# Eleven of sixteen shared-expert steps placed between attention and the expert blocks

### Which function is being tuned?

```python
def _L0_ffn_ref(x, shared_gate, shared_up, shared_down, gate_w, up_w, down_w, router_w, routing_bias):
    ...
    shared = jnp.einsum('bsi,hi->bsh', jax.nn.silu(jnp.einsum('bsh,ih->bsi', x, shared_gate)) * jnp.einsum('bsh,ih->bsi', x, shared_up), shared_down)
    logits = jnp.einsum('bsh,eh->bse', x, router_w) + routing_bias
    probs = jax.nn.sigmoid(logits)
    scores, indices = jax.lax.top_k(probs, TOP_K)
    scores = scores / jnp.sum(scores, axis=-1, keepdims=True)
    ...
    g = jax.nn.silu(jnp.einsum('th,ehi->tei', xf, gate_w))
    u = jnp.einsum('th,ehi->tei', xf, up_w)
    combined = jnp.einsum('tei,eih,te->th', g * u, down_w, w)
    return shared + combined.reshape(b, s, h)
...
x = x + ga * _L0_attn_ref(h, ...)
h = _layernorm(x, axis=-1) * (1 + cb) + sb
x = x + gb * _L0_ffn_ref(h, ...)
```

### What does the change do?

Steps 0 to 10 of the shared expert are issued after the last attention output and before the first expert block, in a fixed order between the instructions of the last two routing rounds; steps 11 to 15 stay at the end. A step's result no longer stays in PSUM until `combine`: ScalarE copies it over the step's own input in `h_all`, and `combine` reads it there. The last round gets its own index tile and scatters from `new_rows`, so it needs no copied rows, and GpSimd takes the exponentials of both rounds ahead of their scatters. The table of blocks is made right after the last round's places. Tokens are numbered so that a partition's four tokens of a step lie side by side in the expert results, and the load of a step reads 4 KB per partition in one piece. A branch for extreme growth (not taken with these inputs) redoes the eleven steps. The diff is cut to its core:

```diff
+EARLY = 11
 BLOCKS = TOP * TOKENS // BLOCK + E - 1
 REGION = TOKENS + STEP
...
-            sp.wait_ge(s_dn, BLOCKS)
+            sp.wait_ge(s_dn, EARLY + BLOCKS)
...
                 sp.dma_start(y_in[:, u, :, :, :], y_steps[ds(j * STEP, STEP), :, :].rearrange(
-                    "(n p) k d -> p n k d", p=P)).then_inc(s_yin[u], 16)
+                    "(p n) k d -> p n k d", n=ST)).then_inc(s_yin[u], 16)
...
-            def scatter_rows(k, padded, count, parts):
+            def scatter_rows(k, padded, count, parts, places=dest, rows=token_rows):
 
                 alone(padded, count)
                 alone(s_e0, k)
                 alone(s_dest, k)
                 for m in parts:
-                    g.indirect_dma_start(rows_dram, bass.IndirectOffsetOnAxis(ap=dest[:, m:m + 1], axis=0),
-                                         token_rows[:, m % PT, :], None, bounds_check=ROWS - 1,
+                    g.indirect_dma_start(rows_dram, bass.IndirectOffsetOnAxis(ap=places[:, m:m + 1], axis=0),
+                                         rows[:, m % PT, :], None, bounds_check=ROWS - 1,
                                          oob_is_err=False).then_inc(s_sc, 16)
...
-            for n in range(PT):
-                logits_exp(ROUNDS - 1, n)
             update_x(B - 1)
+            logits_exp(ROUNDS - 1, 0)
             inverse_std2(ROUNDS)
+            logits_exp(ROUNDS - 1, 1)
             for u in range(2):
                 h_rows(B - 2 + u, ROUNDS - 1, u, ROUNDS)
-            scatter_rows(ROUNDS - 1, s_fill, ROUNDS * 16 - 16, range(TOP * PT))
+            for n in range(2, PT):
+                logits_exp(ROUNDS - 1, n)
             for n in range(PT):
                 logits_exp(ROUNDS, n)
-            scatter_rows(ROUNDS, s_fill, ROUNDS * 16, range(TOP * PT))
+            scatter_rows(ROUNDS - 1, s_fill, ROUNDS * 16 - 16, range(TOP * PT))
+            scatter_rows(ROUNDS, s_fill, ROUNDS * 16, range(TOP * PT), last_dest, new_rows)
...
+            def write_last_first_expert():
+                sc.wait_ge(s_hr, ROUNDS * 2)
+                sc.wait_ge(s_pick, ROUNDS)
+                a.activation(new_rows[:, :, D + 1], top_f[:, :, 0], ACT.Copy).then_inc(s_e0, 1)
+
+            def sh_high(j, u):
+                if j >= 2:
+                    sc.wait_ge(s_u, item(j) * 2 - 2)
+                a.activation(sh_hi[u], h_all[:, ds(j * STEP, STEP)], ACT.Copy).then_inc(s_ehh, 1)
+
+            def sh_silu(j, i):
+                sc.wait_ge(s_g, item(j) * 2 + i + 1)
+                a.activation(silu[:, i, :], SH_GU[i][0][:, :], ACT.Silu).then_inc(s_silu, 1)
+
+            def sh_copy(j, u):
+                sc.wait_ge(s_dn, item(j) + 1)
+                a.activation(h_all[:, ds(j * STEP, STEP)], SH_DN[u][:, :], ACT.Copy).then_inc(s_xcp, 1)
...
+            sc.wait_ge(s_h2, ROUNDS * 16 - 32)
+            sh_high(0, 0)
             copy_o(B * PAIRS, PAIRS - 1)
             copy_y(B - 1)
+            sh_high(1, 1)
+            a.activation(table[:, :], ones[:, :], ACT.Silu)
+
+            def both_silus(j):
+                sh_silu(j, 0)
+                sh_silu(j, 1)
+
+            both_silus(0)
+            sh_high(2, 0)
+            both_silus(1)
+            sh_copy(0, 0)
+            sh_high(3, 1)
+            both_silus(2)
+            sh_copy(1, 1)
+            copy_h(ROUNDS, 0)
+            sh_high(4, 0)
+            copy_h(ROUNDS, 1)
+            sh_silu(3, 0)
+            copy_h(ROUNDS, 2)
+            sh_silu(3, 1)
+            sh_copy(2, 0)
+            copy_h(ROUNDS, 3)
+            sh_high(5, 1)
+            both_silus(4)
             write_first_expert(ROUNDS - 1)
-            for t in range(PT):
-                copy_h(ROUNDS, t)
-            write_first_expert(ROUNDS)
+            sh_copy(3, 1)
+            for j in range(6, EARLY):
+                sh_high(j, j % 2)
+                both_silus(j - 1)
+                sh_copy(j - 2, j % 2)
+                if j == 7:
+                    write_last_first_expert()
+            both_silus(EARLY - 1)
+            sh_copy(EARLY - 2, EARLY % 2)
+            sh_copy(EARLY - 1, (EARLY - 1) % 2)
...
-            high_h_shared(0, BLOCKS, 1)
+            sh_high(EARLY, EARLY % 2)
             silus(BLOCKS - 1, BLOCK)
             copy_y_out(TURNS, 1)
-            high_h_shared(1, BLOCKS + 1, 0)
-            silus(BLOCKS, STEP)
+            sh_high(EARLY + 1, (EARLY + 1) % 2)
             copy_y_out(TURNS, 2)
-            with sc.Fori(0, STEPS // 2 - 1) as k:
-                high_h_shared(k * 2 + 2, BLOCKS + 2 + k * 2, 1)
-                silus(BLOCKS + 1 + k * 2, STEP)
-                high_h_shared(k * 2 + 3, BLOCKS + 3 + k * 2, 0)
-                silus(BLOCKS + 2 + k * 2, STEP)
-            silus(BLOCKS + STEPS - 1, STEP)
+            both_silus(EARLY)
+            for j in range(EARLY + 2, STEPS):
+                sh_high(j, j % 2)
+                both_silus(j - 1)
+                sh_copy(j - 2, j % 2)
+            both_silus(STEPS - 1)
+            sh_copy(STEPS - 2, STEPS % 2)
+            sh_copy(STEPS - 1, (STEPS - 1) % 2)
...
+            def sh_low(j, u):
+                alone(s_ehh, item(j) + 1)
+                v.tensor_tensor(sh_lo[u], h_all[:, ds(j * STEP, STEP)], sh_hi[u].bitcast(f32), ALU.subtract).then_inc(s_ehl, 1)
+
+            def sh_times(j, u, halves=(0, 1)):
+                for i in halves:
+                    alone(s_silu, item(j) * 2 + i + 1)
+                    alone(s_u, item(j) * 2 + i + 1)
+                    v.tensor_tensor(act[:, u, i, :], SH_GU[i][1][:, :], silu[:, i, :], ALU.mult).then_inc(s_act, 1)
...
+            sh_low(0, 0)
             dve.wait_ge(s_gm, B * PAIRS)
             v.tensor_reduce(flag_p[:, :], grown, AX.X, ALU.max).then_inc(s_gm, 1)
             dve.wait_ge(s_gm, B * PAIRS + 1)
             v.tensor_scalar(flag_p[:, :], flag_p[:, :], GROWTH_MAX, None, ALU.is_ge).then_inc(s_gflag, 1)
-            dve.wait_ge(s_fps, 1)
-            v.tensor_scalar(flag[:, :], Z[0:1, 0:1], 1.0, None, ALU.min).then_inc(s_flag, 1)
-            choose(ROUNDS - 1)
-            weigh(ROUNDS - 2, ROUNDS - 1)
+            dve.wait_ge(s_av, B * PAIRS)
+            sh_low(1, 1)
             moments2(B - 1, 1, ROUNDS)
+            sh_times(0, 0)
+            sh_low(2, 0)
             for u in range(2):
                 normalise2(B - 2 + u, u, ROUNDS)
+            sh_times(1, 1)
+            dve.wait_ge(s_fps, 1)
+            v.tensor_scalar(flag[:, :], FLAG, 1.0, None, ALU.min).then_inc(s_flag, 1)
+            sh_low(3, 1)
+            sh_times(2, 0)
+            sh_low(4, 0)
+            sh_times(3, 1)
+            choose(ROUNDS - 1)
+            sh_low(5, 1)
+            weigh(ROUNDS - 2, ROUNDS - 1)
+            sh_times(4, 0)
+            logits(ROUNDS, LAST_LG)
             places(ROUNDS - 1)
-            logits(ROUNDS)
+            sh_low(6, 0)
+            sh_times(5, 1)
             choose(ROUNDS)
+            sh_low(7, 1)
             weigh(ROUNDS - 1, ROUNDS)
-            places(ROUNDS)
+            sh_times(6, 0)
+            places(ROUNDS, last_dest)
+            table_of_blocks(0)
+            for j in range(8, EARLY):
+                sh_low(j, j % 2)
+                sh_times(j - 1, (j - 1) % 2)
+            sh_times(EARLY - 1, (EARLY - 1) % 2)
...
-                alone(s_dn, BLOCKS + 1 + j)
+                alone(s_xcp, j + 1)
                 if not (isinstance(k, int) and k == 0):
                     alone(s_fin, j - 1)
-                bank = DN[1 - u][:, :].rearrange("p (n d) -> p n d", n=ST)
+                step = h_all[:, ds(j * STEP, STEP)].rearrange("p (n d) -> p n d", n=ST)
                 for t in range(TOP):
                     for n in range(ST):
                         ins = v.scalar_tensor_tensor(acc[:, u, n, :], y_in[:, u, n, t, :],
                                                      wts[:, ds(j * ST + n, 1), t:t + 1].rearrange("p a b -> p (a b)"),
-                                                     bank[:, n, :] if t == 0 else acc[:, u, n, :], ALU.mult, ALU.add)
+                                                     step[:, n, :] if t == 0 else acc[:, u, n, :], ALU.mult, ALU.add)
...
-            low_h(BLOCKS, 1, h_step(0), STEP)
+            sh_low(EARLY, EARLY % 2)
             gate_times_up(BLOCKS - 1, 0, BLOCK)
             y_rows_out(TURNS, 2)
-            low_h(BLOCKS + 1, 0, h_step(1), STEP)
-            gate_times_up(BLOCKS, 1, STEP)
-
-            def two_steps(k):
-                low_h(BLOCKS + 2 + k * 2, 1, h_step(k * 2 + 2), STEP)
-                gate_times_up(BLOCKS + 1 + k * 2, 0, STEP)
-                combine(k * 2, 0, k)
-                low_h(BLOCKS + 3 + k * 2, 0, h_step(k * 2 + 3), STEP)
-                gate_times_up(BLOCKS + 2 + k * 2, 1, STEP)
-                combine(k * 2 + 1, 1, k)
-
-            two_steps(0)
-            with dve.Fori(1, STEPS // 2 - 1) as k:
-                two_steps(k)
-            gate_times_up(BLOCKS + STEPS - 1, 0, STEP)
```

(212 more changed lines are left out.)

39 lines of the change are left out of this document (17 added, 22 removed).

### Where does the old version spend its time?

The page is one execution under the profiler, slowest core; times in us unless marked ns, Lnnn a source line. Parts: engine busy times, 40 slices in busy tenths (PEclk is TensorE's granted clock), DMA queues, the critical chain, the costliest instruction groups (busy, mean ns, idle before and its releaser), DMA issues.

```text
span 1442.2 us, 37915 instructions
## 1 busy us (share of the span) xinstructions
PE 1296.3 (90%) x10935; PEld 1067.6 (74%) x10935; DVE 1090.2 (76%) x3120; ACT 811.4 (56%) x2061; POOL 931.4 (65%) x1426
## 2 busy tenths in 40 slices
PE   6999999999999999999999999999309877878796
PEld 5878888878888887888878888888208666767685
DVE  8888889898998989889898888989224433434487
ACT  5666666666666666667666666666104433334232
POOL 3444776867677686767768676776644665555555
PEclk9999999999999999999999999999659999898898
DMA  8902020202022020201202021120215444444154
GB/s 241 259 12 82 2 86 11 96 15 81 22 74 96 0 96 15 81 29 66 96 0 96 17 79 44 52 97 12 101 59 154 129 129 123 127 122 132 51 160 143
DMA packets 94724, 118.49 MB, mean 82 GB/s; under 512 B 9668, under 2 KB 60535, under 8 KB 94672
## 3 DMA queue, kind: packets, MB, share of 16 engines
q1 hardware_dynamic: 85584, 100.93, 22.3%
q0 software_dynamic: 9088, 16.94, 3.5%
HBM read 50.13 MB, written 61.08 MB: 77 GB/s over the span
## 4 chain that ended last, share of the span: by engine, by line
PE 48%; DVE 23%; issue 13%; SPq 9%; POOL 2%; another core or an unknown queue 1%; DMA 1%; DVEq 1%; ACT 1%; POOLq 0%; ACTq 0%
PE head_banks L1419 10%; PE bank L1430 8%; PE bank L1440 6%; DVE pairs L1071 5%; DVE pairs L1067 5%; PE bank L1343 5%; PE bank L1344 5%; PE bank L1345 4%; DVE A L1093 3%; SPq L399 3%; DVE pairs L1076 2%; PE bank L1381 2%; PE bank L1383 2%; PE bank L1382 2%; DVE xn L910 1%
## 5 line engine op out<-in xcount | busy, mean ns | idle before, releaser
L658 POOL DMA_INDIRECT y_dram<-pairs,y_row x156 | 159.5, 1022 | 126.0 <-issue 103.6
L1343 PE MATMUL bank<-h_hi,big 128*128 128x256 f32 x768 | 237.2, 309 | 3.1 <-DVE h_lo L918 2.8
L1067 DVE TENSOR_TENSOR_SCAN pairs<-pairs 128x128 f32<-128x128 f32 x512 | 231.3, 492 | 2.1 <-issue 0.8
L1419 PE MATMUL head_banks<-pairs 64*128 64x128 f32 x2048 | 225.9, 297 | 4.5 <-DVE A L1093 3.2
L1430 PE MATMUL bank<-A,shared 128*64 128x256 f32 (+1 forms) x2048 | 223.0, 339 | 0.0
L1071 DVE TENSOR_TENSOR_SCAN pairs<-pairs,cap 128x128 f32<-128x128 f32 x512 | 219.4, 468 | 0.0
L1344 PE MATMUL bank<-h_lo,big 128*128 128x256 f32 x768 | 216.8, 282 | 0.0
L1345 PE MATMUL bank<-h_hi,big 128*128 128x256 f32 x768 | 216.4, 282 | 0.0
L485 POOL TENSOR_SCALAR_AFFINE_SELECT A<-A 128x256 f32<-128x256 f32 x256 | 113.5, 443 | 154.6 <-ACT A L768 153.6
L1093 DVE COPY_PREDICATED A<-causal,head_banks 128x384 f32<-128x384 int32 x256 | 150.0, 586 | 68.1 <-PE head_banks L1419 63.7
L1419 PEld LDWEIGHTS head_banks<-pairs 64*128 64x128 f32 x2048 | 155.5, 186 | 61.9 <-issue 41.6
(11 more groups left out here) (191 smaller groups left out, 2804.1 us busy)
## 6 DMA issues: line engine op xcount, KB each, us to landing
rows_dram<-pad_row SPq DMA_DIRECT2D x17, 2080.0 KB, 8.2
ga_all<-rows_dram SPq DMA_DIRECT2D x39, 260.0 KB
pairs<-y_dram SPq DMA_DIRECT2D x16, 512.0 KB, 3.8
pairs<-in_L_ffn_gate_w_dram SPq DMA_DIRECT2D x39, 128.0 KB
pairs<-in_L_ffn_up_w_dram SPq DMA_DIRECT2D x39, 128.0 KB
ga_all<-in_L_ffn_down_w_dram SPq DMA_DIRECT2D x39, 128.0 KB
token_rows<-new_rows SPq DMA_DIRECT2D x16, 260.0 KB, 2.3
mod_rows<-mod_rows_dram SPq DMA_DIRECT2D x32, 128.0 KB, 3.2
```

What stands on the lines that cost most here:

```text
L658: g.indirect_dma_start(y_dram, bass.IndirectOffsetOnAxis(ap=y_row[:, u, n:n + 1], axis=0), y_out[:, u, n, :], None, bounds_check=TOKENS * ...
L1067: v.tensor_tensor_scan(F[:, par, cols], ga_t[:, par, cols], ga_t[:, par, cols], 1.0, ALU.mult, ALU.min)
L1343: t.matmul(dst, hi, m_hi, start=True, stop=False)
L1419: last = t.matmul(S[:, h, c * P:(c + 1) * P], keys[rows, :], queries[rows, :], start=True, stop=True)
```

### What were the times without the change?

| what | value |
|---|---|
| time, median of 3 runs | 1376.72 us (1376.54 to 1378.52) |
| span of the profiled execution | 1442.2 us |
| busy TensorE / VectorE / ScalarE / GpSimd | 90% / 76% / 56% / 65% |
| chain that ended last: TensorE, VectorE, issue, SyncE's queue | 48%, 23%, 13%, 9% |

### Faster or slower?

The edit hardly moved the run time (-0.26%).

The changed kernel takes 1373.02 us as the median of 8 runs (1372.34 to 1375.14), the kernel before 1376.84 us on the same chip (1376.4 to 1378.59). The ratio is 0.9974, with a 95% interval of 0.9965 to 0.9983: faster by 3.8 us, where 17 us had been forecast.

What follows compares the result with a forecast made beforehand. The prediction took the tail to be paced by the shared expert on TensorE and VectorE. A gain of 19 us there less 2 us lost in the gap gave about 17 us, so 1360 us, range 1352 to 1368 us.

Steps and rivals of the forecast that it cites:

- the 3.3 us reckoned: Tail, per step: combine 2.95 us and reload 3.65 us make 6.6 us for two steps, 3.3 us a step.
- 69.7 us in place of 56: Tail after the expert blocks: sixteen steps and a last finish of 3 us come to 56 us, 19 us less.
- The first block would start some 2 us later: Gap between attention and expert blocks: eleven steps, up to 51 us of TensorE work, fit there at 2 us loss.
- The rival: Gap: routing queues behind shared steps, last scatter ends 25 us later, about 1383 us; chance of slower 0.05.
- The expert blocks keep their length: Between gap and tail: the expert blocks keep their work and order, and the first combine still waits for their results.
- What paces the tail: Tail: 4.67 us a step paced by the shared expert becomes 3.3 us a step of combine, finish and reload.
- The sum: Tail, combine's price: eight operations of at most 0.369 us, 2.95 us a step, beside GpSimd's finish of 3.0 us.
- a ring of two buffers: Tail: reloading one of two buffers, 3.65 us, plus a combine, 2.95 us, makes 6.6 us for two steps.

### Why was the prediction wrong?

The prediction had the right sign and the wrong size: it forecast 1360 us (1352 to 1368), a gain of 17 us, and 1373.02 us was measured, a gain of 3.8 us.

**Main cause.** In the tail after the expert blocks (the sixteen combines and finishes), VectorE and GpSimd get in each other's way. An operation of VectorE with both tensor inputs in SBUF stands still while one of GpSimd's two finish operations runs, which read and write SBUF. In the changed kernel both halves of a combine have both inputs in SBUF, as the shared result was moved there from PSUM, and both fall beside the finish, as less work of the shared expert stands between the combines. So the two engines largely take turns: eight unblocked operations would take 2.3 us and GpSimd's two take 2.7, and a step takes 4.11 us in place of the 3.3 us reckoned, the tail 69.7 us in place of 56. With the shared result and the partial sum copied back into PSUM in time for each combine, and every operation of the changed kernel still done, the longest of the 128 operations fell from 1370 to 356 ns, the tail to 57.7 us, and the ratio to the kernel before from 0.9974 to 0.9884 (1360.9 us for the 1376.84 of that kernel). With GpSimd's finish left out and the operands left in SBUF the longest operation fell to 355 ns as well. How much is due to the moved result and how much to the work that no longer stands between the combines isn't shown: the second half of a combine had both inputs in SBUF before the change too, and no run moved back the first half's input alone.

The Trainium skill states this behaviour in "SBUF — State Buffer", section "Who interferes with whom": "A DVE instruction with two SBUF inputs contends with a GpSimd instruction that reads SBUF". DVE is VectorE, there and in the rows. The trace agrees: 1370 ns for an operation whose median is 342 ns.

Point by point:

- *The first block would start some 2 us later, with the eleven steps hidden in the gap between attention and the expert blocks.* The steps are hidden: TensorE's busy time between 1015 and 1078 us rose from 6.7 to 53.4 us, and its wait ahead of the first block fell from 18.7 to 6.0 us. The size of the loss isn't settled. The first block moved from 1074.16 to 1077.67 us, 3.5 us, but in the four other traced kernels with the same gap it began at 1074.45 to 1078.21 us, and in the other trace of the kernel before at 1078.33 us. The rival, by which the routing would queue behind the shared steps and cost 25 us, did not come: the last row scatter was issued at 1068.35 us, against 1066.71 us before.
- *The expert blocks keep their length.* Right: 222.0 us before and 221.4 us after, from the first block's transposes to the first combine.
- *What paces the tail would go from the shared steps to combine, finish and reload, 3.3 us a step.* This step failed, in the price of the combine and in its overlap with the finish. The sum took "at most" 0.369 us for each of eight operations, 2.95 us in all, and let combine and finish run beside each other at no cost, without a reason. But 0.369 us is the mean of 52 operations and no upper bound, and it came from a tail in which GpSimd was mostly silent while both inputs lay in SBUF. In the changed kernel the same operations take 581 and 497 ns in the mean, and a combine in the midst of the tail keeps VectorE for 4.1 us (2.13 and 1.95 us for its halves). The tail is 13.7 us longer than reckoned, against the 13.0 us by which the time was missed.
- *A reload of 3.65 us and a combine of 2.95 us in a ring of two buffers would set the pace, 3.3 us a step.* They did not: with four buffers in place of two the step stayed at 4.11 us. With the finish left out a step took 3.3 us, as reckoned, but in part by luck: there a combine takes 2.4 us in place of 2.95, and a load lands 4.1 us after its issue in the median in place of 3.65.

A hint had been in the first trace of the kernel before. Two of its combines met GpSimd with both inputs in SBUF: the second one only at the end of an addition, and its four operations took 1.29 us; the last one for a whole addition, and they took 2.31 us, against 1.14 us in the others. In the second trace of that kernel the last combine is this row:

```profile
1365.18 2.23 DVE L1279 SCALAR_TENSOR_TENSOR shared<-pairs,wts,shared 128x128 f32<-128x128 f32 x4
```

Of the 3.8 us that were gained, the traces show 1.6 (spans of 1375.0 and 1373.4 us): the tail gives 4.6, and the first combine starts 2.9 us later. The remaining 2.2 us are scatter between executions: the traced one of the changed kernel took 1375.14 us, the longest of its eight, 2.1 above their median.

### What carries over to other kernels?

The duration of a VectorE operation is a price for its neighbours as well as for its shape: before it is carried into another schedule, look at where its inputs lie and at what GpSimd does beside it. A result that is moved from PSUM to SBUF to free a bank may make its reader slower; here a copy by an idle ScalarE back into a free bank was worth 12 us, from the ratios 0.9974 and 0.9884. Where the chain of waits shows a ring of equal lengths, take one link out before believing it.

### What did the runs show of the hardware?

- VectorE's `scalar_tensor_tensor` with one tensor from SBUF, one from PSUM and its per-partition factor in SBUF isn't disturbed by GpSimd: 339 to 356 ns for 128 of them, with GpSimd busy for 41 of 58 us. With both tensors in SBUF single ones took up to 1370 ns. It is the second tensor in SBUF that counts, not the factor.
- GpSimd pays too, but less: its gate operation takes 1.39 us in the mean beside blocked VectorE operations and 1.26 us in the later steps of the runs with the sum in PSUM. In the kernel before it took 1.49 us where VectorE's split of the input, with both inputs in SBUF, had just begun, and 1.26 us in the last two steps, where there is no split.
- One trace of a kernel can be far from its timed runs: 1442.2 us of span against a median of 1376.84 us, and of the 67.2 us to a second trace 62.5 lay in one stage, the expert blocks. What lengthened it in that execution stays open. The span should be held against the timed median before durations of that stage are used.
